# An eight-layer attention and feed-forward kernel on eight cores: products of zeros at other places, eight clamps moved, stationary values in three cross attentions, semaphores cleared without a second barrier, another opening of the first cross attention

## The chip, the cores and the metric

The kernel runs on one Trainium2 chip, on eight of its cores (two dies of four). One launch computes the whole output. The metric is the device time of the slowest core in microseconds (us), and the time shown is the median of several executions.

The engines are called PE (TensorE, matrix products), DVE (VectorE), ACT (ScalarE), POOL (GpSimd) and SP (SyncE, which here issues transfers). PE writes to PSUM, which has eight banks of 512 float32 columns; the other operands lie in SBUF.

## The reference

x has four sequences of 512 tokens with 256 features, and ctx_768 has 64 context tokens of 192 features for each sequence. Four layers follow one another; each is a cross attention and a feed-forward block, each on a LayerNorm of x, added to x:

```python
x = x + L0_xattn(layernorm(x), ctx)   # 16 heads of 64
x = x + L0_ffn(layernorm(x))          # two linear layers, each with 3 gated low-rank adapters
x = x + L1_xattn(layernorm(x), ctx)   # 8 heads of 32, biases
x = x + L1_ffn(layernorm(x))          # quantised linear, depthwise convolution, silu, quantised linear
x = x + L2_xattn(layernorm(x), ctx)   # 16 heads of 16, then relu MLP 256-512-256
x = x + L2_ffn(layernorm(x))          # 6 layers of local attention (window 64) and a gated MLP
x = x + L3_xattn(layernorm(x), ctx)   # 16 heads of 16
x = x + L3_ffn(layernorm(x))          # shared expert plus 2 of 8 routed experts
```

The cross attention is the usual one:

```python
q, k, v = x @ Wq + bq, y @ Wk + bk, y @ Wv + bv          # split into heads
attn = softmax(einsum("bhqd,bhkd->bhqk", q, k) * scale)
out = einsum("bhqk,bhkd->bhqd", attn, v) @ Wo + bo
```

## The kernel before

Each core holds half of one sequence, 256 tokens of its own, and computes the other half (its neighbour's) besides, up to the local attention's last need of it. So a section works on two chunks of 256 tokens, b = 0 and b = 1, but l3x, which has one. x lies by feature: 2 x 128 features on the partitions, tokens along a row.

The program is a row of sections: start, l0x, l0f, l1x, l1f, l2x, l2f, l3x, l3f, store; x is cross attention and f the feed-forward part, so l2f is the six-layer transformer. A section has one instruction stream for each engine, and inside it the engines wait for one another by semaphores. `Section.block` (L91 to L100) ends a section: all engines meet, POOL clears the section's semaphores, and all engines meet a second time (`all_engine_barrier`, L97). There are nine such boundaries.

`keep_warm` (L103) issues products of zeros, 128x512 in bfloat16, which no result uses; the table WARM says how many stand at which place. LayerNorm (L109 to L158) takes the mean by a product with a constant matrix (L131), centres on DVE (L143), squares on ACT (L152), takes the variance by a product (L137), forms 1/std by Ln and Exp on ACT (L156, L158) and scales on DVE (L148).

`cross_attention` (L418) serves l0x, l1x, l2x and l3x. The order on each engine is a list of steps written out by hand: an opening (`pe_lead`, `dve_lead`, `act_lead`, L537 to L543), a common lead with the queries and the score products for the maximum, then `heads(b)` and `tail(b)` for each chunk. For a pair of heads j, PE forms the transposed scores ("exact" L655 and "shift" L660), ACT the exponentials (L885), and `value` (L671 to L682) multiplies: the exponentials, 128 keys x 128 tokens, are the stationary operand, loaded for each of two halves of the tokens, and the values with a column of ones for each head (34 or 66 columns) move. The result lies by token. DVE takes the reciprocal of the denominators (L811) and multiplies (L818); in the tail PE transposes the result (L691), ACT copies it and adds the bias bv (L876), and PE multiplies by the output matrix (L707, or L719 and L727 where an MLP follows).

l0x is larger (16 heads of 64, "SPLIT"): the normed x and the query weights are split into a rounded high and a bfloat16 low part, so that each product is three (L41, L42, L43). The query weights' parts are made by ACT (L897) and DVE (L838), those of x by ACT (L900) and DVE (L841). PE's opening there is mean, 15 products of zeros, keys, variance, keys, values of the context (`val_in`, L600), then the queries. POOL splits the output weights (L567, L569) and then the next section's weights (`MoleWeights.split`, L237 and L239, twice each).

In l0f (`mole`, L2693) the down products of chunk 1 are followed by the gates' chain on DVE (L2880 to L2892). Between them stand eight clamps of l1f's weights on DVE (L308, `clamp_piece`), one after each down product's own DVE work. POOL makes the rounded part of the hidden layer (L2752) and casts two masks of the later transformer (L2754, L2755).

## Time and profile before

| what | value |
|---|---|
| executions, us | 1060.96, 1055.14, 1055.88 (median 1055.88) |
| the profiled execution's own time, us | 1058.82 |
| its span on the slowest core (core 5), us | 1057.0 |
| spans of the eight cores, us | 1043.7 to 1057.0 |
| mean granted TensorE clock of the cores | 0.955 to 0.968 |
| busy share of core 5 | PE 92%, DVE 58%, ACT 47%, POOL 40% |
| sections on core 5, from the first product on, us | l0x 6, l0f 98.9, l1x 158.2, l1f 195.8, l2x 244.1, l2f 303.0, l3x 990.4, l3f 1021.0 |

The span runs from the first to the last instruction of the slowest core; 1.8 us of the execution's time lie around it. "Granted clock" is the TensorE clock in each stretch as a part of 2.4 GHz: 1.00 is 2.4 GHz, 0.50 is 1.2 GHz, and a value between is a stretch that held both. A matmul of float32 operands appears as two records, so x4 can be two products.

### The profile page before, as it was taken

How to read it: one execution, taken by the hardware profiler on the slowest of the kernel's cores; microseconds unless marked ns; L12 is line 12 of the kernel's file. 1: busy time of each engine (PE TensorE's matmuls, PEld its weight loads, DVE VectorE, ACT ScalarE, POOL GpSimd, SP SyncE). 2: the span in 40 equal slices, each digit the busy share in tenths (PEclk: the TensorE clock that was granted, in tenths of full speed). 3: DMA queues.
4: the chain of work that ended last, by engine and by line, in shares of the span. 5: the costliest groups of instructions: out<-in, count | busy, mean ns of one | idle time of the engine just before them, and what ended most of it. 6: DMA issues, size and time to landing. Idle time of an engine off the chain costs nothing. (4 is left out here: it accounts for less than half of the span.)

```text
span 1057.0 us, 22694 instructions; the slowest of 8 cores (1043.7 to 1057.0 us)
## 1 busy us (share of the span) xinstructions
PE 977.2 (92%) x9129; PEld 675.5 (64%) x9129; DVE 611.6 (58%) x1422; ACT 492.0 (47%) x1039; POOL 427.6 (40%) x404
## 2 busy tenths in 40 slices
PE   8799879898989999999999999999998999899887
PEld 4476656534755777676757677775867676656555
DVE  4443674576336575757576576747664767553632
ACT  2233212342235565647564575646564765453132
POOL 0800230206506555619371566528372853460000
PEclk8899988999889999999999999999999999899799
DMA  8201500004012232222422333122513341333000
GB/s 215 75 2 50 175 1 1 1 1 121 22 40 51 72 94 81 71 65 51 130 60 47 77 98 118 31 66 57 145 41 88 81 129 51 85 79 88 1 1 11
DMA packets 57444, 70.66 MB, mean 67 GB/s; under 512 B 19136, under 2 KB 39548, under 8 KB 57084
## 3 DMA queue, kind: packets, MB, share of 16 engines
q1 hardware_dynamic: 57340, 69.21, 24.2%
q8 instruction: 73, 1.20, 0.5%
q14 instruction: 31, 0.25, 0.1%
HBM read 58.28 MB, written 0.26 MB: 55 GB/s over the span
## 5 line engine op out<-in xcount | busy, mean ns | idle before, releaser
L41 PE MATMUL l2f_ps<-l2f_in_wqkv,l2f_xs 128*128 128x512 f32 x272 | 153.8, 565 | 0.5 <-DVE l2f_sin_part L2308 0.4
L2501 POOL TENSOR_TENSOR l2f_w_low<-l2f_in_weight_slots,l2f_w 128x512 bf16<-128x512 f32 (+4 forms) x84 | 66.9, 807 | 161.0 <-ACT l2f_w L2592 160.8
L2488 POOL TENSOR_TENSOR l2f_by_token<-l2f_by_token,l2f_sin_part 128x512 f32<-128x512 f32 x90 | 114.8, 1283 | 28.2 <-DVE l2f_sin_part L2308 28.1
L2501 POOL TENSOR_TENSOR l2f_in_wqkv_low<-l2f_in_weight_slots,l2f_in_wqkv 128x512 bf16<-128x512 f32 x60 | 76.5, 1288 | 90.6 <-ACT l2f_in_wqkv L2592 90.3
L42 PE MATMUL l2f_ps<-l2f_in_wqkv_low,l2f_xs 128*128 128x512 bf16 x272 | 106.3, 391 | 0.0
L43 PE MATMUL l2f_ps<-l2f_in_wqkv,l2f_xs_low 128*128 128x512 bf16 x272 | 105.7, 389 | 0.0
L42 PE MATMUL l2f_ps<-l2f_lows,l2f_w 128*128 128x256 bf16 (+10 forms) x374 | 100.3, 270 | 0.0
L2496 POOL TENSOR_TENSOR l2f_by_token<-l2f_by_token,l2f_rnorm 128x512 f32<-128x512 f32 x90 | 92.5, 1044 | 8.3 <-ACT l2f_rnorm L2550 7.2
L2157 PE MATMUL l2f_ps<-l2f_qT,l2f_wo 128*128 128x256 f32 (+1 forms) x384 | 87.2, 378 | 3.7 <-ACT l2f_qT L2587 2.1
L2304 DVE TENSOR_TENSOR l2f_by_token<-l2f_ps,l2f_in_rotary 128x512 f32<-128x512 f32 x90 | 61.6, 684 | 46.7 <-ACT l2f_qk_squares L2534 45.9
L41 PE MATMUL l2f_ps<-l2f_xn_high,l2f_w 128*128 128x256 f32 (+7 forms) x242 | 80.3, 350 | 0.4 <-DVE l2f_lows L2370 0.4
L2157 PEld LDWEIGHTS l2f_ps<-l2f_qT,l2f_wo 128*128 128x128 f32 x384 | 70.5, 202 | 14.0 <-ACT l2f_qT L2587 2.8
L2534 ACT ACTIVATE l2f_qk_squares<-l2f_ps 128x512 f32<-128x512 f32 x90 | 53.6, 595 | 51.6 <-PE l2f_ps L43 48.2
L2320 DVE TENSOR_REDUCE l2f_max_by_token<-l2f_ps 128x4 f32<-128x512 f32 (+1 forms) x96 | 57.4, 639 | 27.6 <-PE l2f_ps L2059 27.6
L2379 DVE SCALAR_TENSOR_TENSOR l2f_ps<-l2f_ps,l2f_b,l2f_gate 128x256 f32<-128x256 f32 (+7 forms) x66 | 30.0, 455 | 69.9 <-ACT l2f_gate L2613 69.7
L41 PEld LDWEIGHTS l2f_ps<-l2f_in_wqkv,l2f_xs 128*128 128x128 f32 x272 | 51.6, 190 | 28.3 <-issue 3.6
L42 PEld LDWEIGHTS l2f_ps<-l2f_in_wqkv_low,l2f_xs 128*128 128x128 bf16 x272 | 26.4, 97 | 65.4 <-issue 62.3
L43 PE MATMUL l2f_ps<-l2f_xn_high,l2f_w_low 128*128 128x256 bf16 (+7 forms) x242 | 63.4, 263 | 0.0
L2327 DVE RECIPROCAL l2f_recip<-l2f_ps 128x4 f32<-128x4 f32 (+1 forms) x96 | 16.8, 175 | 79.0 <-PE l2f_ps L2127 79.0
L2308 DVE TENSOR_TENSOR l2f_sin_part<-l2f_ps,l2f_in_rotary 128x512 f32<-128x512 f32 x90 | 61.1, 679 | 0.0
L2309 DVE TENSOR_REDUCE l2f_sumsq<-l2f_qk_squares 128x8 f32<-128x512 f32 x90 | 60.7, 674 | 0.0
L2024 PE MATMUL l2f_ps<-ident,l2f_by_token 128*128 128x128 f32 x360 | 54.4, 276 | 4.3 <-POOL l2f_by_token L2496 2.8
(488 smaller groups left out, 2283.6 us busy)
## 6 DMA issues: line engine op xcount, KB each, us to landing
l2f_in_weight_slots<-in_L_ffn_Wqkv SPq DMA_DIRECT2D x72, 256.0 KB, 3.3
l2f_v_by_window<-l2f_v_by_window SPq DMA_DIRECT2D x40, 260.0 KB, 3.9
l2f_in_weight_slots<-in_L_ffn_W SPq DMA_DIRECT2D x36, 256.0 KB, 2.9
l2f_wo<-in_L_ffn_Wo SPq DMA_DIRECT2D x6, 1024.0 KB, 6.1
l2f_in_rotary<-in_rotary SPq DMA_DIRECT2D x6, 512.0 KB, 5.5
l0f_in_w<-in_L_ffn_W SPq DMA_DIRECT2D x2, 1024.0 KB, 11.9
l1f_in_weights<-in_L_ffn_w SPq DMA_DIRECT2D x2, 1024.0 KB, 9.2
l0x_in_wq<-in_L_xattn_w_q SPq DMA_DIRECT2D x1, 1024.0 KB, 8.9
```

Of the source, the lines that this page charges most:

```text
L41: pe.matmul(out, weights[0].bitcast(F32R), moving[0].bitcast(F32R), start=start, stop=False)
L42: pe.matmul(out, upper(weights[0]), moving[1], start=False, stop=False)
L43: return pe.matmul(out, weights[1], upper(moving[0]), start=False, stop=stop)
L2024: ins = pe.transpose(ps[:, bank, c * P:(c + 1) * P], qk_tok[:, t % 2, u * BANK + c * P:u * BANK + (c + 1) * P], K.ident[:, :])
L2157: ins = pe.matmul(ps[:, Y_BANK, m * T + first:(m + 1) * T], wo[:, p, m * P:(m + 1) * P], qT[:, p, first:T], start=p == 0 and m == 0, stop= ...
L2304: dve.tensor_tensor(to, part, cos, ALU.mult)
L2308: dve.tensor_tensor(sn, swapped, sin, ALU.mult).then_inc(qk_taken.sem, 1)
L2309: dve.tensor_reduce(ss[:, t, u, :], sq[:, n % 2, :].rearrange("p (h d) -> p h d", d=hd), AX.X, ALU.add).then_inc(sum_ready.sem, 1)
L2320: dve.tensor_reduce(top, tiles, AX.X, ALU.max).then_inc(rough_maxed.sem, 1)
L2488: pool.tensor_tensor(part, part, tsn[:, n % 2, :], ALU.add).then_inc(rope_ready.sem, 1)
L2496: pool.tensor_tensor(view, view, r, ALU.mult).then_inc(tok_ready.sem, 1)
L2501: pool.tensor_tensor(low, raw, w, ALU.subtract).then_inc(done.sem, 1)
```

## The change

It has five parts.

- **Semaphores.** The second meeting of all engines is gone. The semaphores that a section used are cleared at its end as before, but their numbers are given out again only after the next section's clear.
- **Values.** In l1x, l2x and l3x the values (128 keys x 64 or 32 columns, two heads) are stationary and the exponentials move, 256 tokens at once, so the result lies by feature. A second product with ones in place of the values gives each feature's denominator in the other half of the bank. ACT takes Ln and Exp(-1 times) of the denominators for each 128 features, and DVE multiplies once. The transposes, ACT's copies and the three zeros products ahead of the output product go. The bias bv becomes a 65th row of the context's second part: a row of ones in ctx, and bv in row 64 of wv, brought by two small transfers in place of one.
- **l0x's opening.** On PE the variance comes ahead of the keys and `val_in` after the queries and the mean of chunk 1; on DVE and ACT the norm's scale and split come ahead of the query weights. DVE's wait for the output bias moves from the first key to the first update. POOL waits for chunk 1's split before it splits l0f's weights.
- **Clamps.** The eight clamps go from l0f's second half to l1x's tail of chunk 0, four after each output step of DVE's list.
- **Zeros.** l0f: five products more ahead of chunk 1's variance, four ahead of its low-rank product, two ahead of the last turn. l3f: 7, 8 and 17 in place of 5, 6 and 8. At the ends of l0x, l0f, l1x, l2x and l3x four each, at l2f's end eight; l1f keeps its twelve.

The diff, cut to its core (the waits that follow from it, and the lines that call `keep_warm` at the end of l1f, l2f and l0f, are left out):

```diff
@@ -21,10 +21,13 @@
 CK = ((0, 128), (1, 64))
+ONE_ROW = 64
 EPS = 1e-5
...
-WARM = {"start": 10, "l0f": (4, 6, 7), "l1f": (4, 3, 3, 4, 6, 4, 4), "l3f": (5, 6, 8), "l0x": (2, 4, 3, 6, 4, 5, 15), "l1x": (3, 2, 2, 3, 3, 3), "l2f": (10, 6, 13), "l2x": (3, 2, 2, 3, 3, 3), "l3x": (3, 2, 2, 3, 3, 3)}
+WARM = {"start": 10, "l0f": (4, 6, 7, 5, 4, 2), "l1f": (4, 3, 3, 4, 6, 4, 4), "l3f": (7, 8, 17), "l0x": (2, 4, 3, 6, 4, 5, 15), "l1x": (3, 2, 2, 3, 3, 3),
+        "l2f": (10, 6, 13), "l2x": (3, 2, 2, 3, 3, 3), "l3x": (3, 2, 2, 3, 3, 3)}
+WARM_END = {"l0x": 4, "l0f": 4, "l1x": 4, "l1f": 12, "l2x": 4, "l2f": 8, "l3x": 4}
@@ -77,7 +80,8 @@
         self.nc, self.ctx, self.name = nc, ctx, name
-        self.signals = signals or ctx
+        self.retired = None if signals else ExitStack()
+        self.signals = signals or self.retired
         self.numbers = []
@@ -94,10 +98,20 @@
                 self.nc.gpsimd.sem_clear(range(own[first], own[end - 1] + 1))
-            self.nc.all_engine_barrier()
+            release_signals()
+            RETIRED.append(self.retired)
...
         return self.ctx.enter_context(self.nc.Block())
+
+
+RETIRED = []
+
+
+def release_signals():
+
+    while RETIRED:
+        RETIRED.pop().close()
@@ -506,7 +532,9 @@
             if ffn:
-                main = [("turn", b, 0), ("turn", b, 1)] + [("up", b, f) for f in range(HF)] + [("down", b, f) for f in range(HF)]
+                main = [("up", b, f) for f in range(HF)] + [("down", b, f) for f in range(HF)]
+            elif not SPLIT:
+                main = [("out", b, c) for c in range(NC)]
             else:
@@ -534,13 +562,13 @@
         if SPLIT:
-            pe_lead = [("mean", 0), ("warm", 0, FREE_BANK, WARM[name][6]), ("key", 0, 0), ("var", 0), ("key", 0, 1), ("val_in", 0)]
-            dve_lead = [("mean", 0), ("query_weights", 0, 0), ("scale", 0), ("query_weights", 0, 1), ("split", 0), ("key", 0, 0), ("key", 0, 1)]
-            act_lead = [("mean", 0), ("query_weights", 0, 0), ("query_weights", 0, 1), ("var", 0), ("split", 0), ("val_in", 0)]
+            pe_lead = [("mean", 0), ("warm", 0, FREE_BANK, WARM[name][6]), ("var", 0), ("key", 0, 0), ("key", 0, 1)]
+            dve_lead = [("mean", 0), ("scale", 0), ("split", 0), ("query_weights", 0, 0), ("query_weights", 0, 1), ("key", 0, 0), ("key", 0, 1)]
+            act_lead = [("mean", 0), ("var", 0), ("split", 0), ("query_weights", 0, 0), ("query_weights", 0, 1)]
         else:
...
         lead = [("warm", 0, FREE_BANK, W_XN)]
-        lead += [("query", 0, c) for c in range(NC)] + [("mean", 1)] * (B > 1)
+        lead += [("query", 0, c) for c in range(NC)] + [("mean", 1)] * (B > 1) + [("val_in", 0)] * SPLIT
         for n in range(NT * CH):
@@ -568,6 +596,8 @@
                 if split is not None:
+                    if SPLIT:
+                        pool.wait_ge(xn_split.sem, xn_split.at(1, 1))
@@ -671,6 +701,11 @@
                 pe.wait_ge(p_ready.sem, p_ready.at(b, j + 1))
+                if not SPLIT:
+                    c, rows = j // GP, slice(j % GP * 2 * hd, (j % GP + 1) * 2 * hd)
+                    pe.matmul(ps[rows, c, 0:T], vblk[:, j, :], prob[:, j % 4, :], start=True, stop=True)
+                    pe.matmul(ps[rows, c, T:2 * T], own[:, :], prob[:, j % 4, :], start=True, stop=True).then_inc(o_ready.sem, 1)
+                    return
                 if j >= 2:
@@ -761,20 +801,27 @@
                     down(b, *at)
+            keep_warm(K, pe, ps[:, QUERY_BANK, :], WARM_END[name])
...
             dve.memset(vblk[:, :, :], 0.0)
+            if not SPLIT:
+                dve.memset(own[:, :], 0.0)
             dve.memset(mT[:, :], 0.0)
...
             dve.tensor_copy(negpair[0:16, :, :], K.negident[:, :].rearrange("h (j e) -> h j e", e=1).broadcast_to([16, 16, KEYS]))
-            dve.memset(vblk[0:KEYS, :, hd:hd + 1], 1.0)
-            dve.memset(vblk[KEYS:P, :, OW - 1:OW], 1.0).then_inc(vclear.sem, 1)
+            if SPLIT:
+                dve.memset(vblk[0:KEYS, :, hd:hd + 1], 1.0)
+                dve.memset(vblk[KEYS:P, :, OW - 1:OW], 1.0).then_inc(vclear.sem, 1)
+            else:
+                dve.memset(own[0:KEYS, 0:hd], 1.0)
+                dve.memset(own[KEYS:P, hd:2 * hd], 1.0).then_inc(vclear.sem, 1)
...
                 dve.wait_ge(k_ready.sem, n + 1)
-                if n == 0:
+                if n == 0 and biased:
                     dve.wait_ge(vec_loaded.sem, W.n_vectors)
@@ -800,6 +847,11 @@
                                   AX.X, ALU.max).then_inc(s_max.sem, 1)
+
+            def value_by_feature(b, c):
+
+                dve.wait_ge(rec_ready.sem, rec_ready.at(b, c + 1))
+                dve.tensor_tensor(oT[:, c, :], ps[:, c, 0:T], rec[:, c, :], ALU.mult).then_inc(o_norm.sem, 1)
@@ -852,10 +907,17 @@
                     dve.tensor_copy(mT[0:H, :], ps[0:H, 7, 0:T]).then_inc(mt_taken.sem, 1)
-                elif what == "value":
+                elif what == "value" and SPLIT:
                     value(b, *at)
+                elif what == "value" and at[0] % GP == GP - 1:
+                    value_by_feature(b, at[0] // GP)
                 elif what == "update":
                     update(b)
+                if what == "out" and b == 0:
+                    share = -(-len(between) // NC)
+                    for work, n in spare[:share]:
+                        work(dve, n)
+                    spare = spare[share:]
@@ -867,15 +929,19 @@
                     src = ps[half, V_BANK:V_BANK + VB, 0:VW].rearrange("p a (j g e) -> p (a j) g e", g=2, e=hd)
-                    ins = act.activation(vblk[half, :, g * (hd + 1):g * (hd + 1) + hd], src[:, :, g, :], ACT.Copy)
+                    first = g * OW // 2
+                    ins = act.activation(vblk[half, :, first:first + hd], src[:, :, g, :], ACT.Copy)
                 ins.then_inc(v_taken.sem, 1)
...
                 act.wait_ge(ot_ready.sem, ot_ready.at(b, c + 1))
-                if biased:
-                    act.activation(oT[:, c, :], ps[:, 2 + c % 2, 0:T], ACT.Identity, bias=bv[:, c:c + 1]).then_inc(ot_taken.sem, 1)
-                else:
-                    act.activation(oT[:, c, :].bitcast(F32R), ps[:, 2 + c % 2, 0:T], ACT.Copy).then_inc(ot_high.sem, 1)
+                act.activation(oT[:, c, :].bitcast(F32R), ps[:, 2 + c % 2, 0:T], ACT.Copy).then_inc(ot_high.sem, 1)
+
+            def denominators(b, c):
+                act.wait_ge(o_ready.sem, o_ready.at(b, GP * (c + 1)))
+                act.activation(lden[:, c, :], ps[:, c, T:2 * T], ACT.Ln).then_inc(log_den.sem, 1)
+                act.wait_ge(log_den.sem, log_den.at(b, c + 1))
+                act.activation(rec[:, c, :], lden[:, c, :], ACT.Exp, scale=-1.0).then_inc(rec_ready.sem, 1)
@@ -2719,15 +2788,16 @@
-        W_VAR, W_XN, W_UP = WARM["l0f"]
+        W_VAR, W_XN, W_UP, W_VAR_NEXT, W_LOW_NEXT, W_TURN = WARM["l0f"]
         order = [("mean", 0), ("warm", UP_BANK, W_VAR), ("var", 0), ("scale", 0), ("warm", UP_BANK, W_XN), ("low", 0, 0), ("warm", UP_BANK, W_UP)]
...
             order += [("up", b, c) for c in range(4, 8)] + [("lora", b, 1)]
-            order += [("mean", b + 1)] * more + [("down", b, c) for c in range(4)] + [("var", b + 1)] * more
+            order += [("mean", b + 1)] * more + [("down", b, c) for c in range(4)] + [("warm", LOW_BANK, W_VAR_NEXT), ("var", b + 1)] * more
             order += [("parts", b), ("down", b, 4), ("low", b, 1)] + [("scale", b + 1)] * more
-            order += [("down", b, c) for c in range(5, 8)] + [("turn", b, 1)] + [("low", b + 1, 0)] * more
+            order += [("down", b, c) for c in range(5, 8)] + [("warm", UP_BANK, W_TURN)] * (1 - more) + [("turn", b, 1)]
+            order += [("warm", UP_BANK, W_LOW_NEXT), ("low", b + 1, 0)] * more
             order += [("lora2", b), ("update", b)] + [("wmean", b)] * more
@@ -2911,8 +2982,6 @@
                     bitnet_in.scale_piece(dve, *at)
-                elif what == "down" and b == 1:
-                    bitnet_in.clamp_piece(dve, *at)
                 elif what == "update":
```

PE's opening of l0x, the rows from the products of zeros on, before:

```order
L131 MATMUL l0x_ps<-x,mean_matrix 128x256 x2
L106 MATMUL l0x_ps<-zeros 128x512 x15
L591 MATMUL l0x_ps<-ctx,l0x_in_wk 128x64 x8
L137 MATMUL l0x_ps<-l0x_squares,mean_matrix 128x256 x2
L591 MATMUL l0x_ps<-ctx,l0x_in_wk 128x64 x8
L600 MATMUL l0x_ps<-l0x_in_wv,ctx 128x512 x4
L106 MATMUL l0x_ps<-zeros 128x512 x2
L41 MATMUL l0x_ps<-l0x_xn_high,l0x_wq_high 128x256
```

and with the change, to the first queries, and then from the last query to the second group of score products:

```order
L145 MATMUL l0x_ps<-x,mean_matrix 128x256 x2
L120 MATMUL l0x_ps<-zeros 128x512 x15
L151 MATMUL l0x_ps<-l0x_squares,mean_matrix 128x256 x2
L621 MATMUL l0x_ps<-ctx,l0x_in_wk 128x64 x16
L120 MATMUL l0x_ps<-zeros 128x512 x2
L44 MATMUL l0x_ps<-l0x_xn_high,l0x_wq_high 128x256
...
L46 MATMUL l0x_ps<-l0x_xn_high,l0x_wq_low 128x256
L145 MATMUL l0x_ps<-x,mean_matrix 128x256 x2
L630 MATMUL l0x_ps<-l0x_in_wv,ctx 128x512 x4
L671 MATMUL l0x_ps<-l0x_kblk,l0x_qT 128x128 x8
L120 MATMUL l0x_ps<-zeros 128x512 x4
```

The variance (L137, now L151) went ahead of all keys, and the four val_in products (L600, now L630) stand behind the queries and the mean of chunk 1, directly ahead of the score products.

DVE at the end of l0f, the last chunk's low parts, clamps and gates, before:

```order
L301 TENSOR_SCALAR l1f_in_weights<-l1f_in_weights,l1f_in_weight_scale 128x512 x4
L2905 TENSOR_TENSOR l0f_hidden_low<-l0f_hidden,l0f_hidden_high 128x256 x4
L308 TENSOR_SCALAR l1f_in_weights<-l1f_in_weights 128x512 x5
L2880 TENSOR_REDUCE l0f_lowrank<-l0f_ps 128x64
L2881 TENSOR_REDUCE l0f_gate_max<-l0f_lowrank 128x2
L2882 TENSOR_TENSOR l0f_gates<-l0f_lowrank,l0f_gate_max 128x6
L2884 TENSOR_REDUCE l0f_gate_sum<-l0f_gates 128x2
L2885 RECIPROCAL l0f_gate_sum<-l0f_gate_sum 128x2
L2887 SCALAR_TENSOR_TENSOR l0f_gates<-l0f_gates,l0f_gate_sum 128x6
L2892 TENSOR_TENSOR l0f_gated<-l0f_lowrank,l0f_gates 128x4x24 x2
L308 TENSOR_SCALAR l1f_in_weights<-l1f_in_weights 128x512 x3
L2920 SCALAR_TENSOR_TENSOR x<-l0f_ps,l0f_in_b,x 128x256 x2
```

and with the change, where the clamps' new place in l1x follows:

```order
L2976 TENSOR_TENSOR l0f_hidden_low<-l0f_hidden,l0f_hidden_high 128x256 x4
L2951 TENSOR_REDUCE l0f_lowrank<-l0f_ps 128x64
L2952 TENSOR_REDUCE l0f_gate_max<-l0f_lowrank 128x2
L2953 TENSOR_TENSOR l0f_gates<-l0f_lowrank,l0f_gate_max 128x6
...
L854 TENSOR_TENSOR l1x_outT<-l1x_ps,l1x_recip 128x256
L848 TENSOR_REDUCE l1x_max_by_token<-l1x_ps 128x8 x2
L327 TENSOR_SCALAR l1f_in_weights<-l1f_in_weights 128x512 x8
L909 CAST l1x_max_by_head<-l1x_ps 8x256
L880 SCALAR_TENSOR_TENSOR x<-l1x_ps,l1x_in_bo,x 128x256 x2
```

The reduction of the gates' products (L2880, now L2951) follows the last low part directly. In l1x eight clamps (L327) stand between the reduction of the next chunk's score maximum and the cast that PE's next shift product waits for (L909).

PE in the last heads and the tail of l2x, chunk 1, before:

```order
L679 MATMUL l2x_ps<-l2x_vblk,l2x_prob 128x34 x4
L655 MATMUL l2x_ps<-l2x_qT,l2x_kblk 128x256 x2
L660 MATMUL l2x_ps<-l2x_max_by_head,l2x_negpair 128x256 x2
L679 MATMUL l2x_ps<-l2x_vblk,l2x_prob 128x34 x8
L106 MATMUL l2x_ps<-zeros 128x512 x3
L691 MATMUL l2x_ps<-ident,l2x_out_by_token 128x128 x4
L106 MATMUL l2x_ps<-zeros 128x512 x3
L719 MATMUL l2x_ps<-l2x_outT,l2x_in_w 128x256 x8
L727 MATMUL l2x_ps<-l2x_hid,l2x_in_w 128x256 x8
```

and with the change:

```order
L706 MATMUL l2x_ps<-l2x_prob,l2x_vblk 32x256
L707 MATMUL l2x_ps<-l2x_prob,l2x_ones_of_head 32x256
L706 MATMUL l2x_ps<-l2x_prob,l2x_vblk 32x256
L707 MATMUL l2x_ps<-l2x_prob,l2x_ones_of_head 32x256
L706 MATMUL l2x_ps<-l2x_prob,l2x_vblk 32x256
L707 MATMUL l2x_ps<-l2x_prob,l2x_ones_of_head 32x256
L706 MATMUL l2x_ps<-l2x_prob,l2x_vblk 32x256
L707 MATMUL l2x_ps<-l2x_prob,l2x_ones_of_head 32x256
L120 MATMUL l2x_ps<-zeros 128x512 x3
L759 MATMUL l2x_ps<-l2x_outT,l2x_in_w 128x256 x8
L767 MATMUL l2x_ps<-l2x_hid,l2x_in_w 128x256 x8
L120 MATMUL l2x_ps<-zeros 128x512 x4
```

Two head pairs that took four products of 34 columns, 128 stationary columns each, now take four of 256 columns with 32 stationary columns each, and neither transposes nor a second group of zeros stand ahead of the MLP's first product.

## Rows read from the trace of the kernel before

**Rows 1.** PE by stretch, core 5: from:to, length, PE busy (records), granted clock, DMA.

```profile
20.70:29.70 9.00, 9.00 (x11) 0.50 1.04 302
...
50.30:55.50 5.20, 5.20 (x23) 0.58 0.00 0
...
129.90:136.70 6.80, 6.80 (x31) 0.50 0.00 0
...
154.00:167.20 13.20, 10.92 (x29) 0.50 0.00 0
...
283.00:291.00 8.00, 8.00 (x39) 0.53 0.00 0
...
304.00:310.60 6.60, 5.74 (x14) 0.50 0.52 160
...
990.00:1000.10 10.10, 9.73 (x24) 0.50 0.00 0
```

**Rows 2.** Timeline of l0x's opening: start, length, engine, line, operation [idle before <-releaser].

```profile
10.73 1.89 PE L106 MATMUL l0x_ps<-zeros 128*128 128x512 bf16 x8
...
19.73 0.69 DVE L841 TENSOR_TENSOR l0x_xn_low<-l0x_squares,l0x_xn_high 128x512 bf16<-128x512 f32 x1
...
20.67 1.22 PE L600 MATMUL l0x_ps<-l0x_in_wv,ctx 128*128 128x512 f32 x1 [1.57 <-DMA l0x_in_wv<-in_L_xattn_w_v]
...
44.77 4.83 POOL L239 TENSOR_TENSOR l2f_in_wqkv_low<-l0f_in_w,l2f_in_wqkv 128x2048 bf16<-128x2048 f32 x1
...
45.94 4.22 DVE L841 TENSOR_TENSOR l0x_xn_low<-l0x_squares,l0x_xn_high 128x512 bf16<-128x512 f32 x1 [0.70 <-ACT l0x_xn_high L900]
...
50.30 0.55 PE L41 MATMUL l0x_ps<-l0x_xn_high,l0x_wq_high 128*128 128x256 f32 x1 [6.39 <-DVE l0x_xn_low L841]
```

**Rows 3.** Timeline at the boundary of l0x and l0f.

```profile
97.17 0.88 DVE L826 SCALAR_TENSOR_TENSOR x<-l0x_ps,l0x_in_bo,x 128x256 f32<-128x256 f32 x2 [1.07 <-PE l0x_ps L43]
...
98.87 0.98 PE L131 MATMUL l0f_ps<-x,mean_matrix 128*128 128x256 f32 x2 [1.74 <-PEq L97]
```

**Rows 4.** Timeline in the middle of l0f, chunk 0 to chunk 1.

```profile
121.89 1.13 PE L137 MATMUL l0f_ps<-l0f_squares,mean_matrix 128*128 128x256 f32 x4 [1.43 <-ACT l0f_squares L152]
...
122.95 1.07 PE L2784 MATMUL l0f_ps<-l0f_hidden,l0f_in_a_r 128*32 128x256 f32 x16
...
123.06 0.48 ACT L156 ACTIVATE l0f_rstd<-l0f_ps,eps 128x256 f32<-128x256 f32 x1 [1.22 <-PE l0f_ps L137]
...
128.99 0.38 PE L2774 MATMUL l0f_ps<-l0f_in_a_r,l0f_squares 128*128 128x27 f32 x2 [1.19 <-ACT l0f_gatedT L2947]
```

**Rows 5.** Timeline at the end of l0f.

```profile
148.33 2.09 POOL L2755 CAST key_masks<-l0f_key_masks_f 128x2048 bf16<-128x2048 f32 x1
...
148.59 3.45 DVE L308 TENSOR_SCALAR l1f_in_weights<-l1f_in_weights 128x512 f32<-128x512 f32 x5
...
152.59 0.17 DVE L2882 TENSOR_TENSOR l0f_gates<-l0f_lowrank,l0f_gate_max 128x6 f32<-128x6 f32 x1
...
154.11 0.69 PE L2791 MATMUL l0f_ps<-ident,l0f_gated 128*128 128x128 f32 x2 [3.91 <-DVE l0f_gated L2892]
```

**Rows 6.** Timeline: the cast in l1x's tail; values and the next products in l2x and l3x.

```profile
185.73 0.41 DVE L854 CAST l1x_max_by_head<-l1x_ps 8x256 bf16<-8x256 f32 x1 [2.72 <-PE l1x_ps L668]
...
264.19 0.98 PE L679 MATMUL l2x_ps<-l2x_vblk,l2x_prob 128*128 128x34 f32 x8
...
288.24 2.75 PE L679 MATMUL l2x_ps<-l2x_vblk,l2x_prob 128*128 128x34 f32 x12
...
293.93 3.62 PE L719 MATMUL l2x_ps<-l2x_outT,l2x_in_w 128*128 128x256 f32 x16
...
1013.01 1.11 PE L679 MATMUL l3x_ps<-l3x_vblk,l3x_prob 128*128 128x34 f32 x8 [0.18 <-DVE l3x_out_by_token L818]
...
1017.30 1.89 PE L707 MATMUL l3x_ps<-l3x_outT,l3x_in_wo 128*128 128x256 f32 x8
```

**Rows 7.** Timeline in l3f, the first product behind the top-two choice.

```profile
1032.48 0.41 PE L1323 MATMUL l3f_ps<-ident,l3f_weights 128*64 128x128 f32 x2 [2.11 <-DVE l3f_weights L1437]
```

60 lines of the change are left out of this document (43 added, 17 removed).

## The prediction

> **What bounds the kernel now.** I read the granted clock of PE by stretch first, then the timelines of the places that the change touches, and in them the idle time ahead of PE and its releaser. PE is busy for 92% of the span, so two things can be won: time in which PE waits, and time in which it works at 1.2 instead of 2.4 GHz. Seven stretches outside the transformer stand at a granted clock of 0.50 to 0.58, 58.9 us together [rows 1]. In four of them PE hardly pauses (busy equals length), so the clock itself is the bound; in those from 154, 304 and 990 us it also waits.
>
> The longest wait is in l0x: 6.39 us until PE may start chunk 1's queries, released by DVE's low part of x [rows 2]. That DVE instruction took 4.22 us, the same one 0.69 us for chunk 0. It started at 45.94 and ended at 50.16, and POOL's weight split L239, which reads SBUF too, ran from 44.77 to 49.60, so the one waited for the other. In l0f PE waits 1.43 and 1.19 us in the middle [rows 4], and 3.91 us at the end, for the gates' chain on DVE, which begins behind five clamps [rows 5].
>
> **Boundaries.** DVE's update ends at 98.05, PE starts at 98.87: 0.82 us [rows 3], and there are nine such places. One of two meetings and the clear leave the path; the other meeting and the jump stay. No row splits the gap, so each boundary gives between 0 and 0.82; I take half, 9 x 0.41 = -3.7 (0 to -7.4). The zeros added at section ends stand beside DVE's update, 0.88 for two [rows 3]: four zeros last 4 x 0.213 = 0.85, from eight in 1.89 with 0.40 for the last [rows 2]. Cost 0; at the lower clock, or for l2f's eight, up to 1 us stands out once or twice.
>
> **l0x's opening.** val_in waits 1.57 us for wv and starts at 20.67 [rows 2]; its eight records (four products) fill most of the stretch to 29.7, all at 0.50 [rows 1]. At 1.02 us a record that is 8.1 us, at full clock 4.05. Behind the queries it finds wv landed and PE long at work: -4.05. Of the wait some 0.9 goes, since DVE's xn_low, done at 20.42 before [rows 2], is now ahead of the query weights and the queries then wait for those. Sum -5.0; if the clock is low at the new place too, -0.9. The queries must still wait for the query weights' low parts, and ACT's copy of val_in's result now stands ahead of the score products, about 1.2 us, hidden before by the queries; I have left that inside the 0.9.
>
> POOL's split of l0f's weights now waits for chunk 1's own split, so that POOL is idle while DVE scales and splits chunk 1. The idle 6.39 goes, and l0f needs these weights only some 50 us later: -6.4. Behind the idle the clock stood at 0.58 for 5.2 us [rows 1]; at 1.00 they are 3.0: -2.2. What is late next: POOL's four instructions now lie beside chunk 0's heads, where DVE multiplies PSUM by SBUF; the blocked one had both inputs in SBUF [rows 2], so I take these as free. l0x: -13.6. The Trainium skill (page "SBUF — State Buffer", section "Who interferes with whom") names the same line: two SBUF inputs contend with a GpSimd instruction that reads SBUF, one outside the two-port modes does not; no row here shows the heads beside POOL.
>
> **l0f.** Five zeros (1.07) and four (0.85) fit the waits of 1.43 and 1.19 [rows 4], so they delay nothing. The stretch 129.9 to 136.7, 6.80 busy at 0.50 [rows 1], begins behind the second wait; at full clock 3.4 would go. I take -2.9, since ACT and DVE pace part of it (0 to -3.4).
>
> At the end the five clamps run from 148.59 to 152.04 [rows 5]. Without them the gates' chain could begin 3.4 us earlier. But its third instruction (L2882, two SBUF inputs) would meet POOL's cast of a mask, 148.33 to 150.42, as the first clamp did: four clamps need 152.04 - 150.42 = 1.62, so 0.40 each, and the first took the rest, 1.8. So if L2882 is held likewise, it moves from 152.59 to 150.42, -2.1; if not, -3.4. It has two SBUF inputs as xn_low, which was held [rows 2], and I take -2.1. The Trainium skill (same page and section) speaks for this too: by its rule the second to be issued waits to the end of the first, which speaks against the larger gain; the sum would be 1.3 lower without it. Two zeros ahead of the turn: -0.8 for the turn and the products behind it, 0.50 from 154 on [rows 1]; 0 if that fails. l0f: -5.8.
>
> **l1x.** From 154 to 167.2 PE is busy for 10.92 us at 0.50 [rows 1]. Full clock would take 5.5 off; ACT, DVE and the boundary stand between the products, so -3.0 (0 to -5.5). The eight clamps cost 8 x 0.40 = 3.2 ahead of the cast L854; DVE sat idle 2.72 there [rows 6], so +0.5 (up to +3.2 if the new tail leaves no idle).
>
> **Tails.** Before: values, zeros, transposes, ACT's copies, zeros, output. l3x: values end at 1014.12, output 1017.30 to 1019.19 [rows 6]. Now: values, Ln, Exp, one DVE multiply, output, whose first half (0.95) goes with the first 128 features. Ln took 0.48 in LayerNorm [rows 4]; with Exp alike and half of 0.88 for DVE [rows 3] the chain is 1.4. So 1014.12 + 1.4 + 0.95 = 1016.5: -2.7. The same in l1x, where the clock is full: -1.5. In l2x the MLP needs both halves: from 290.99 to 293.93 now 1.4: -1.5 [rows 6]. The multiply is a new wait on DVE, about 1 us for Ln and Exp; behind it in chunk 0 stand chunk 1's query copies, which PE needs only in the tail. bv's small transfers are issued a section ahead, and the row of ones is set in the start section: 0, since val_in waits for nothing in the later sections.
>
> **Values.** Sixteen times in the three sections two head pairs stand together. Before they took 0.98 us, 0.91 without the overlap [rows 6]. Now they are four products of 256 columns, 0.43 each by 1.89 for four [rows 6]. One behind another: 1.72, +0.8. But the products of different pairs write different stationary columns, and eight products with 32 such columns took 1.07 together [rows 4]: at that rate four take 0.53, -0.4. Two products of one pair must share columns, so the truth lies between; I take +0.25 (three of four in line, less what lies beside the next): +4.0, from -6 to +13.
>
> The 283 to 291 stretch in l2x, 8.00 us at 0.53 [rows 1], held values of 34 columns, 2.75 for six products [rows 6] against 0.98 for four. With 256 columns moving I expect full clock: 4.2, so -3.5 (0 to -3.8).
>
> **The rest.** Zeros at l2x's and l2f's ends: l2f's first stretch, 5.74 busy at 0.50 [rows 1], -1.6 (0 to -2.9); l3x's first, 9.73 busy, where DVE's 16 key instructions keep pace, -1.0 (0 to -4.9). l3f's extra thirteen zeros (2.8 us) lie in waits such as the 2.11 [rows 7]: 0, up to +2.8.
>
> **Sum.** -3.7 - 13.6 - 5.8 - (3.0 - 0.5 + 1.5) - (1.5 + 3.5) - 1.6 - (1.0 + 2.7) + 4.0 = -33.4. Against the profiled execution's 1058.82 that is 1025.4. This execution lies 2.9 above the median of the runs shown, 1055.88; against that it is 1022.5. I give 1023.
>
> **The rivals.**
> - *The clock stays low.* In every stretch zeros or denser products must keep it; if half of the clock's terms (4.05 + 2.2 + 2.9 + 0.8 + 3.0 + 3.5 + 1.6 + 1.0 + about 1 in l3x's tail = 20) fail, the sum is -23.4, 1032.5; if all, 1042.5. For: l1x's and l3x's starts show waits that the zeros do not fill [rows 1]. Against: the zeros in l0f's middle fit the gaps. Chance 0.20.
> - *The values' products run in line*, +0.8 a time: +13 in place of +4, 1031.5. For: two products share their columns. Against: 1.07 for eight [rows 4]. Chance 0.10.
> - *POOL's block moves on* to another DVE instruction in l0x, and 6.4 + 2.2 do not come: 1031. Against: the heads' multiplies read PSUM. Chance 0.07.
> - *More than forecast*: boundaries give the whole gap, the values overlap as in rows 4: -33.4 - 3.7 - 8 = -45, 1011. Chance 0.07.
> - *Slower.* The heads of the three cross attentions run in line and at 0.50: a time costs 3.4 for 0.91, +2.5, and the score products double, +0.9; 16 x 3.4 = 54, against 37 of other gains: 1072. It decides from 2.3 us a time. For: l2x's chunk 1 did run at 0.53. Against: those were 34 columns, and chunk 0 took 0.98 [rows 6]. Chance 0.03.
>
> **The numbers.** The forecast has 0.53. 1008 to 1038 takes in the first four cases but the tail of the clock's. A change under 0.5%, 5.3 us, cannot be told from none here. Over it on the fast side: 0.93; within: 0.04 (the clock's rival together with another); slower: 0.03.
>
> **What would show it.** val_in behind the queries at 1.00; no DVE instruction of 4 us before chunk 1's queries, and PE's idle there under 1 us; the gates' L2882 at the end of POOL's cast; boundary gaps near 0.4; two head pairs' values in 1.1 to 1.4 us; no stretch at 0.5 from 130 to 137 and 283 to 291, shifted by the gains. The prediction is wrong where l0x gives under 9 us, or the three cross attentions together lose.

## The result and the profile after

The changed kernel takes 1028.16 us (median of 4 executions, 1026.52 to 1030.36) against 1056.97 (4 executions, 1055.14 to 1060.96): a ratio of 0.9724, 95% interval 0.9689 to 0.9759. It is faster by 28.8 us; forecast were 33.4 and 1023 us, range 1008 to 1038. In some executions a few cores run at a lower clock whatever the kernel, mostly to be seen in the transformer l2f; so parts are compared here by the lengths of their sections, not by single times.

The head of the page of the kernel after:

```profile
span 1028.6 us, 22514 instructions; the slowest of 8 cores (1017.0 to 1028.6 us)
```

The cores' mean clocks rose from 0.955 to 0.968 to 0.977 to 0.990. Where the 26.6 us of the mean span went (1049.6 to 1023.0) shows in the lengths of the sections, from a section's first product to the next one's, taken from the timelines of all eight cores of both profiled executions (mean, us). The forecast of a section includes one boundary at 0.41 and its share of the +4.0 for the values:

| section | before | after | difference | forecast |
|---|---|---|---|---|
| l0x | 91.24 | 81.06 | -10.2 | -14.0 |
| l0f | 58.73 | 54.63 | -4.1 | -6.2 |
| l1x | 37.54 | 35.03 | -2.5 | -3.4 |
| l1f | 48.25 | 48.24 | 0.0 | -0.4 |
| l2x | 58.57 | 55.71 | -2.9 | -3.4 |
| l2f | 680.79 | 682.20 | +1.4 | -2.0 |
| l3x | 31.62 | 25.32 | -6.3 | -3.1 |
| l3f to the end | 36.62 | 34.75 | -1.9 | -0.4 |

PE by stretch, core 0 after, at the places of [rows 1] (from:to, length, PE busy, granted clock, DMA):

```profile
16.30:17.50 1.20, 1.20 (x5) 0.50 1.10 206
17.00:22.00 5.00, 4.67 (x20) 0.50 1.03 337
27.20:31.30 4.10, 4.10 (x9) 1.00 0.83 216
40.90:46.00 5.10, 5.10 (x41) 1.00 0.00 0
118.00:122.00 4.00, 3.88 (x19) 0.57 0.02 4
139.40:151.60 12.20, 11.90 (x37) 0.59 0.01 1
261.00:272.00 11.00, 10.93 (x70) 1.00 0.01 1
282.70:290.00 7.30, 5.19 (x22) 1.00 0.46 144
968.50:978.50 10.00, 8.39 (x31) 0.83 0.00 0
```

val_in (27.2), chunk 1's queries (40.9), l2x's chunk 1 (261) and l2f's start (282.7) stand at 1.00. Three stretches are still low: the end of l0x's keys and its first queries (16.3 and 17), l0f behind its middle (118) and l1x's start (139.4). l3x's start (968.5) is low in part, 0.83.

Timeline of l0x's opening after, core 0, against [rows 2]:

```profile
11.28 6.30 PE L621 MATMUL l0x_ps<-ctx,l0x_in_wk 128*128 128x64 f32 x32
...
27.15 4.18 PE L630 MATMUL l0x_ps<-l0x_in_wv,ctx 128*128 128x512 f32 x8
32.72 0.63 PE L671 MATMUL l0x_ps<-l0x_kblk,l0x_qT 128*128 128x128 bf16 x8 [1.39 <-ACT l0x_vblk L933]
...
40.03 0.69 DVE L896 TENSOR_TENSOR l0x_xn_low<-l0x_squares,l0x_xn_high 128x512 bf16<-128x512 f32 x1 [0.69 <-ACT l0x_xn_high L966]
...
40.80 3.60 POOL L256 TENSOR_TENSOR l2f_in_wqkv<-l0f_in_w,one 128x2048 fp32r<-128x2048 f32 x1 [11.01 <-DVE l0x_xn_low L896]
...
40.87 0.35 PE L44 MATMUL l0x_ps<-l0x_xn_high,l0x_wq_high 128*128 128x256 f32 x1
```

The sixteen key products of 64 columns (two records each) now stand in one row, 6.30 us. DVE's low part of chunk 1 takes 0.69 in place of 4.22, POOL starts behind it, and chunk 1's queries start at 40.87 with no wait, in place of 50.30. Ahead of the score products stands a new wait of 1.39 on ACT's copy of the values; it is in all eight cores, and behind it cores 0 and 5 work for some 3 us at 0.50.

The boundary of l0x and l0f, against [rows 3]:

```profile
85.63 0.88 DVE L880 SCALAR_TENSOR_TENSOR x<-l0x_ps,l0x_in_bo,x 128x256 f32<-128x256 f32 x2 [1.08 <-PE l0x_ps L46]
...
86.83 1.10 PE L145 MATMUL l0f_ps<-x,mean_matrix 128*128 128x256 f32 x4 [0.37 <-PEq L466]
```

From the update's end, 86.51, to PE 0.32 us, in place of 0.82. Ahead of the sections behind, from the last work of DVE or PE to PE's start, it is 0.30 to 0.64, in place of 0.78 to 1.23. The 0.64 is at l1f's end, where l1f's length did not change. Two rows of core 0 after and one of core 0 before (200.00) show what took l1f's part, and the last is PE's start of l2x after:

```profile
181.48 1.77 POOL L1048 TENSOR_TENSOR l1f_conv_diagonals<-ident,l1f_in_conv_w 128x256 f32<-128x256 f32 x3
182.85 0.68 DVE L1164 TENSOR_TENSOR l1f_largest<-l1f_largest,l1f_rstd 128x256 f32<-128x256 f32 x1 [1.12 <-ACT l1f_rstd L1300]
...
200.00 0.43 DVE L1096 TENSOR_TENSOR l1f_largest<-l1f_largest,l1f_rstd 128x256 f32<-128x256 f32 x1 [1.11 <-ACT l1f_rstd L1232]
...
225.89 1.10 PE L145 MATMUL l2x_ps<-x,mean_matrix 128*128 128x256 f32 x4 [0.64 <-PEq L995]
```

POOL clears the semaphores before it begins l1f's work, and now does so while the other engines are already at work: its first instruction there starts 0.26 us behind PE's (177.91 and 177.65), where it started with it before (194.79 and 194.81). So its diagonals end later, at 183.25, and a DVE instruction with two SBUF inputs takes 0.68 in place of 0.43 beside them, in all eight cores (0.67 to 0.68). This costs the 0.25 that the shorter gap at l1f's end (0.64 in place of 0.90) saves.

l0f's middle and end, against [rows 4, 5]:

```profile
108.89 1.13 PE L151 MATMUL l0f_ps<-l0f_squares,mean_matrix 128*128 128x256 f32 x4 [0.39 <-ACT l0f_squares L166]
...
115.97 1.05 PE L2844 MATMUL l0f_ps<-l0f_in_a_r,l0f_squares 128*128 128x27 f32 x8 [0.32 <-ACT l0f_gatedT L3016]
...
134.29 2.09 POOL L2825 CAST key_masks<-l0f_key_masks_f 128x2048 bf16<-128x2048 f32 x1
...
135.18 1.21 DVE L2953 TENSOR_TENSOR l0f_gates<-l0f_lowrank,l0f_gate_max 128x6 f32<-128x6 f32 x1
...
137.74 0.44 PE L2861 MATMUL l0f_ps<-ident,l0f_gated 128*128 128x128 f32 x2 [1.20 <-DVE l0f_gated L2963]
...
139.45 1.89 PE L120 MATMUL l0f_ps<-zeros 128*128 128x512 bf16 x4
139.56 0.88 DVE L2989 SCALAR_TENSOR_TENSOR x<-l0f_ps,l0f_in_b,x 128x256 f32<-128x256 f32 x2 [1.87 <-PE l0f_ps L2901]
...
141.63 2.04 PE L145 MATMUL l1x_ps<-x,mean_matrix 128*128 128x256 f32 x4 [0.30 <-PEq L2762]
```

The zeros fill most of the two waits in the middle (0.39 and 0.32 are left). The third gates' instruction, L2953, was 0.17 before; it is held 1.21 us and ends at 136.39, with POOL's cast (134.29 + 2.09 = 136.38). PE waits 1.20 for the turn in place of 3.91. The four zeros at the end run at half clock, 1.89 us to 141.34, while DVE's update is done at 140.44: they keep PE from the meeting for 0.9 us.

The clamps' new place in l1x, and the values of l2x and the tail of l3x, against [rows 6]:

```profile
166.75 2.76 DVE L327 TENSOR_SCALAR l1f_in_weights<-l1f_in_weights 128x512 f32<-128x512 f32 x8
169.43 0.41 DVE L909 CAST l1x_max_by_head<-l1x_ps 8x256 bf16<-8x256 f32 x1
...
169.89 0.28 PE L690 MATMUL l1x_ps<-l1x_max_by_head,l1x_negpair 128*128 128x256 bf16 x1 [1.06 <-DVE l1x_max_by_head L909]
...
245.50 0.63 PE L706 MATMUL l2x_ps<-l2x_prob,l2x_vblk 128*32 128x256 f32 x4
245.96 0.61 PE L707 MATMUL l2x_ps<-l2x_prob,l2x_ones_of_head 128*32 128x256 f32 x4
...
989.48 0.65 PE L707 MATMUL l3x_ps<-l3x_prob,l3x_ones_of_head 128*32 128x256 f32 x3
...
990.72 1.92 PE L745 MATMUL l3x_ps<-l3x_outT,l3x_in_wo 128*128 128x256 f32 x8
```

Two head pairs take 245.50 to 246.57 = 1.07 us (forecast 1.23, before 0.98). The single records behind these rows begin in twos, one of each pair, at 245.50, 245.74, 245.96 and 246.18, with 0.01 us between the two: the pairs run side by side, and the two products of one pair in line. In l3x the output product begins 0.6 us behind the last values (989.48 + 0.65 = 990.13), where it was 3.2 behind them. In l3f the wait of [rows 7], 2.11 us, is now 0.17 in core 0.

### The profile page after: what moved, and what is told of

Same layout as the page of the kernel before. It is cut to its first block and busy times, and to the rows that moved or that the text cites. A ratio compares the mean times of both kernels' runs of the same rounds, so it can differ in the third digit from the quotient of the medians.

```text
span 1028.6 us, 22514 instructions; the slowest of 8 cores (1017.0 to 1028.6 us)
## 1 busy us (share of the span) xinstructions
PE 961.1 (93%) x9094; PEld 656.9 (64%) x9146; DVE 597.1 (58%) x1372; ACT 495.2 (48%) x1049; POOL 428.3 (42%) x404
## 5 line engine op out<-in xcount | busy, mean ns | idle before, releaser
L45 PE MATMUL l2f_ps<-l2f_in_wqkv_low,l2f_xs 128*128 128x512 bf16 x246 | 96.0, 390 | 0.0
L2225 PE MATMUL l2f_ps<-l2f_qT,l2f_wo 128*128 128x256 f32 (+1 forms) x384 | 84.0, 367 | 2.1 <-ACT l2f_qT L2656 2.1
L2603 ACT ACTIVATE l2f_qk_squares<-l2f_ps 128x512 f32<-128x512 f32 x90 | 53.5, 594 | 50.9 <-PE l2f_ps L46 45.7
L2225 PEld LDWEIGHTS l2f_ps<-l2f_qT,l2f_wo 128*128 128x128 f32 x384 | 67.4, 192 | 12.1 <-ACT l2f_qT L2656 2.8
L44 PEld LDWEIGHTS l2f_ps<-l2f_in_wqkv,l2f_xs 128*128 128x128 f32 x272 | 51.6, 190 | 29.1 <-issue 4.2
```

The lines of the kernel that those rows point to most:

```text
L44: pe.matmul(out, weights[0].bitcast(F32R), moving[0].bitcast(F32R), start=start, stop=False)
L45: pe.matmul(out, upper(weights[0]), moving[1], start=False, stop=False)
L2225: ins = pe.matmul(ps[:, Y_BANK, m * T + first:(m + 1) * T], wo[:, p, m * P:(m + 1) * P], qT[:, p, first:T], start=p == 0 and m == 0, stop= ...
```

## The experiments

All start from the changed kernel. Section lengths are means over eight cores of the profiled execution. Kernels in which a section's own code is the same still differ there: l0x is 79.3 to 81.1, l0f 53.1 to 54.7, l1x 34.3 to 36.5, l2x 54.6 to 56.0; l3x (25.3) and l3f (34.7) differ by 0.1 or less. A difference inside such a spread is not shown by the section's length alone. l2f, whose work no experiment edits, is 678 to 688, so whole times tell little here:

| kernel | executions, us |
|---|---|
| the changed kernel | 1030.36, 1026.52, 1028.82, 1027.5 |
| opening undone | 1032.35, 1031.95, 1052.86, 1052.46 |
| POOL's wait taken out | 1049.48, 1044.57, 1045.5 |
| old order, POOL's wait kept | 1045.13 |
| clamps back in l0f | 1022.98 |
| zeros as before | 1028.28, 1042.36, 1048.97, 1046.01 |
| l0f's middle zeros out | 1026.3, 1137.36, 1032.86, 1028.82 |
| values by token | 1050.33, 1051.43, 1049.14, 1157.92 |
| second meeting back | 1052.28, 1032.47, 1083.41, 1032.81 |
| better version, first step | 1037.93, 1022.03, 1036.37, 1019.98 |

**The opening undone** (the old three lists, val_in in the lead, POOL's wait out):

```diff
-            pe_lead = [..., ("var", 0), ("key", 0, 0), ("key", 0, 1)]
+            pe_lead = [..., ("key", 0, 0), ("var", 0), ("key", 0, 1), ("val_in", 0)]
-        lead += [("query", 0, c) for c in range(NC)] + [("mean", 1)] * (B > 1) + [("val_in", 0)] * SPLIT
+        lead += [("query", 0, c) for c in range(NC)] + [("mean", 1)] * (B > 1)
-                    if SPLIT:
-                        pool.wait_ge(xn_split.sem, xn_split.at(1, 1))
```

> The changed kernel with the old opening of l0x (the three lists, val_in ahead of the queries) and without POOL's wait for chunk 1's split. Theory A, the opening and POOL's wait gave what l0x gained: l0x lasts 9 to 10.5 us longer in the mean of the cores (81.1 now, 91.2 before), PE idles 4 to 6 us again ahead of chunk 1's queries, time +9 to +10. Rival B, most of it came from elsewhere (the boundaries, the start section): under +5.

l0x is 90.56 in place of 81.06: the opening is worth 9.5, and with the boundary (0.5, below) that is nearly all of l0x's 10.2. PE idles 2.1 to 4.8 us ahead of chunk 1's queries, where 4 to 6 was expected, and the shortest execution is 5.4 over the changed kernel's shortest, not 9 to 10: l2f was 3.7 shorter. Two more kernels split the opening.

**POOL's wait alone taken out:**

```diff
-                    if SPLIT:
-                        pool.wait_ge(xn_split.sem, xn_split.at(1, 1))
```

> The changed kernel, POOL no longer waiting for chunk 1's split. Theory A, POOL's four instructions then run from about 31 to 48 us and hold DVE's scale and low part of chunk 1, which stand at 42 and 43 us: one or both take 3 to 5 us in place of 0.69, PE idles 3 to 5 us ahead of chunk 1's queries, l0x +3.5 to +5 (81.1 now). Rival B, the new order alone moved the two clear of POOL: l0x within 1 us.

l0x 87.22, +6.2, more than either theory had. Timeline of core 0, where the block is back:

```profile
37.95 3.60 POOL L256 TENSOR_TENSOR l2f_in_wqkv<-l0f_in_w,one 128x2048 fp32r<-128x2048 f32 x1
...
38.52 3.58 DVE L162 TENSOR_TENSOR l0x_squares<-l0x_centered,l0x_rstd 128x512 f32<-128x512 f32 x1
...
41.63 4.84 POOL L258 TENSOR_TENSOR l2f_in_wqkv_low<-l0f_in_w,l2f_in_wqkv 128x2048 bf16<-128x2048 f32 x1
...
42.80 4.22 DVE L894 TENSOR_TENSOR l0x_xn_low<-l0x_squares,l0x_xn_high 128x512 bf16<-128x512 f32 x1 [0.70 <-ACT l0x_xn_high L964]
...
47.16 0.55 PE L44 MATMUL l0x_ps<-l0x_xn_high,l0x_wq_high 128*128 128x256 f32 x1 [6.39 <-DVE l0x_xn_low L894]
```

Both DVE instructions with two SBUF inputs are held: each ends 0.55 us behind POOL's (41.55 and 42.10, 46.47 and 47.02). In the changed kernel POOL's splits lie beside the heads, where DVE's multiply of PSUM by SBUF takes 0.42 us, and 0.42 again later with POOL idle (all sixteen in core 0). Both halves agree with the Trainium skill (page "SBUF — State Buffer", section "Who interferes with whom"), which names two SBUF inputs on DVE against a GpSimd instruction that reads SBUF, and lets the first one finish.

**The old order with POOL's wait kept** (the lists of the first experiment, the wait left in):

> The changed kernel with the old order of the opening (three lists, val_in ahead of the queries), but POOL waiting for chunk 1's split. Theory A, POOL's wait gives some 5 to 6 of the 9.5 us that l0x gained and the order the other 3.5 to 4.5: l0x 84.5 to 86. Rival B, either alone gives nearly all: l0x under 82 (POOL's wait) or over 89 (the order).

l0x 85.37, +4.3. So POOL's wait is worth 5.2 (old order, 90.56 to 85.37) to 6.2 (new order), and the order 3.3 (87.22 against 90.56) to 4.3. With POOL's wait, in either order, PE idles ahead of chunk 1's queries in no core and the clock behind stands at 1.00; without it the idle time is back in every core and the low clock in all but one core of one kernel. So the 5.2 to 6.2 holds the idle time and the low clock behind it together.

**The clamps back in l0f:**

```diff
+                elif what == "down" and b == 1:
+                    bitnet_in.clamp_piece(dve, *at)
-            cross_attention(..., between=[(l1f_in.clamp_piece, n) for n in range(8)])
+            cross_attention(...)
```

> The changed kernel with the eight clamps back in l0f's second half. Theory A, they held the gates' chain: from the last low-rank parts (L2854) to the last turn (L2861) 8.3 us in place of 6.0, l0f +2.0 to +2.5 us (54.6 now in the mean of the cores), l1x -0.5 to -1.1, since PE waited 1.06 us for the cast behind the clamps. Rival B, POOL's cast of the mask holds the chain anyway: l0f under +0.7.

l0f 57.76 (+3.1), l1x 33.15 (-1.9): net the move is worth about 1.2 in these two sections. The one execution of this kernel, 1022.98 us, is shorter than all of the changed kernel's, since l2f was 4.2 and l0x, which the edit leaves alone, 1.8 shorter; so the gain of the move is read from the two sections and not from the time. Timeline of core 3 there:

```profile
136.06 2.09 POOL L2825 CAST key_masks<-l0f_key_masks_f 128x2048 bf16<-128x2048 f32 x1
...
136.32 3.45 DVE L327 TENSOR_SCALAR l1f_in_weights<-l1f_in_weights 128x512 f32<-128x512 f32 x5
...
141.85 0.69 PE L2861 MATMUL l0f_ps<-ident,l0f_gated 128*128 128x128 f32 x2 [3.54 <-DVE l0f_gated L2963]
```

The old wait is back, 3.54 with its two zeros, and in l1x the wait of 1.06 us for the cast behind the clamps is gone: 33.15 is 1.0 under the shortest l1x of the changed kernel (34.13). The rest goes with the clock at its start: in the changed kernel l1x is 34.13 to 34.19 in the cores where it is low for some 2 us, and 35.8 to 36.0 in the others, where it is low for 7 to 8.

**The zeros as before:**

```diff
-WARM = {... "l0f": (4, 6, 7, 5, 4, 2), ... "l3f": (7, 8, 17), ...}
-WARM_END = {"l0x": 4, "l0f": 4, "l1x": 4, "l1f": 12, "l2x": 4, "l2f": 8, "l3x": 4}
+WARM = {... "l0f": (4, 6, 7, 0, 0, 0), ... "l3f": (5, 6, 8), ...}
+WARM_END = {"l0x": 0, "l0f": 0, "l1x": 0, "l1f": 12, "l2x": 0, "l2f": 0, "l3x": 0}
```

> The changed kernel with the products of zeros of the kernel before: none of the 11 added in l0f, none of the 13 in l3f, and none at the section ends (l1f keeps its 12). Theory A, the zeros hold the clock: the stretch in l0f behind chunk 1's variance is at 0.50 for some 6 us again, the starts of l2f and l3x are at 0.50 in most cores, l0f lasts 2 to 3 us longer in the mean of the cores (54.6 now), l2f's and l3x's starts 1 to 2 us each; in all +5 to +8 us. Rival B, the zeros only fill waits, and what holds the clock is that the boundaries are shorter and the values denser: every section within 0.5 us of the changed kernel, time within 2 us.

l1x +1.8, l3x +1.8, l3f +1.6, l0f -0.8, l0x -1.4, l2x -0.2: about 3 together, less than expected, and the shortest execution is 1.8 over the changed kernel's. l3x's start is at 0.50 for 10 us again in seven cores (in the changed kernel for 3 to 7 in five and not at all in three), and l3f is 1.6 to 3.3 longer in five cores, with a stretch at 0.50 from 12 or 13 us on, and the same in the other three. l1x's start, with the end of l0f, ran at 0.50 for some 10 us in all eight cores; in the changed kernel it does so in cores 0, 1, 5 and 7, and for some 3 us in the others. But l1x is 36.5 too in the kernel with the old order of l0x, which has all the zeros. The stretch in l0f's middle did not come back to 6 us: it is as short as with the zeros. l0f is shorter by about the 0.9 that its end's zeros cost above; l0x's 1.4 is hardly more than its spread.

**l0f's middle zeros alone taken out:**

```diff
-WARM = {... "l0f": (4, 6, 7, 5, 4, 2), ...}
+WARM = {... "l0f": (4, 6, 7, 0, 0, 2), ...}
```

> The changed kernel without the 5 and 4 products of zeros in l0f's middle, all else as it is. What is disputed is what these nine do: with them the second turn and the rest of chunk 0 are done at 36.1 us after the section's start in every core; without them, but without any other added zeros either, it was 36.1 too; without them in the first better version it was 37.2, with a stretch at 0.50 of some 6 us in place of 3.5. Theory A, they shorten the low stretch: turn at 37.2 to 37.4, l0f +1.1 to +1.3. Rival B, they only fill waits: 36.1, l0f within 0.2.

l0f 54.67, the same. Timeline of core 0:

```profile
108.33 1.13 PE L151 MATMUL l0f_ps<-l0f_squares,mean_matrix 128*128 128x256 f32 x4 [1.47 <-ACT l0f_squares L166]
...
115.41 1.05 PE L2844 MATMUL l0f_ps<-l0f_in_a_r,l0f_squares 128*128 128x27 f32 x8 [1.19 <-ACT l0f_gatedT L3016]
```

The two waits are back at their old size, and the low clock that follows is as short as with the zeros, 3.4 us in every core. So in this kernel the nine zeros only fill waits, as rival B had it. Times: ratio 0.9733 (0.9698 to 0.9767), no different from the changed kernel's.

**Values by token again** (the exponentials stationary; the bias stays in row 65):

```diff
-                if not SPLIT:
-                    pe.matmul(ps[rows, c, 0:T], vblk[:, j, :], prob[:, j % 4, :], start=True, stop=True)
-                    pe.matmul(ps[rows, c, T:2 * T], own[:, :], prob[:, j % 4, :], start=True, stop=True).then_inc(o_ready.sem, 1)
-                    return
...
-                main = [("up", b, f) for f in range(HF)] + [("down", b, f) for f in range(HF)]
+                main = [("turn", b, 0), ("turn", b, 1)] + [("up", b, f) for f in range(HF)] + [("down", b, f) for f in range(HF)]
```

> The changed kernel with the values' product of the kernel before in l1x, l2x and l3x (exponentials stationary, result by token, transposes, ACT's copies); bv stays in the 65th row. Theory A, the denser products hold the clock in l2x's chunk 1 and the tails are shorter: l2x +2.5 to +4 us and at 0.5 again for some 8 us in most cores, l3x +3 to +5, l1x +1 to +2; time +7 to +10. Rival B, the two products of 256 columns cost what the tail saves, and the clock is held by the zeros at other places: l2x within 1 us, at full clock in chunk 1; time within 3 us.

l3x +4.2, l2x +2.6, l1x +0.1: in l1x, where +1 to +2 was expected, the new product gives nothing. In l2x's chunk 1 every core again has a stretch of 3.4 to 10.2 us at 0.50, and in l3x's second half one of 6.8 to 10.2; in the changed kernel none has either.

**The second meeting back:**

```diff
             RETIRED.append(self.retired)
+            self.nc.all_engine_barrier()
```

> The changed kernel with the second meeting of all engines put back behind the clear. Theory A: PE's gap at a boundary is 0.8 in place of 0.32 to 0.37, +0.4 to +0.5 us in each section, also in l1f, which lasted the same before and after; time +3 to +4. Rival B, the next section's first product waits for something else anyway (DVE's memsets, the table load, PE's own zeros): under +1.5.

l0x +0.36, l1f +0.34, l2x +0.75, l3x +0.98, l3f +0.84; l1x +1.8 and l0f -0.6, where the clock at l1x's start differs. The gaps themselves tell more than the lengths. PE's start of l0f, core 0:

```profile
87.50 1.10 PE L146 MATMUL l0f_ps<-x,mean_matrix 128*128 128x256 f32 x4 [0.89 <-PEq L103]
```

The bracket was 0.37 with one meeting, so +0.52. The other gaps grow by 0.3 (l1f's end) to 0.9 (l2f's end), 0.57 in the mean of seven. So a second meeting costs a different time at each place. Of l3x's 0.98 the rest lies in cores 0, 1 and 3, where l3x's start is at 0.50 for 7 to 10 us; the other five are 0.4 to 0.6 longer. l3f's 0.84 lies behind its last DVE instruction (2.9 us to the span's end, now 3.7).

**A better version, first step.** The profile after shows three losses: the low clock at l0x's keys and first queries, the 1.39 us ahead of the score products, and l1x's start.

```diff
-WARM = {... "l0f": (4, 6, 7, 5, 4, 2), ...}
+WARM = {... "l0f": (4, 6, 7, 0, 0, 6), ...}
-            pe_lead = [..., ("var", 0), ("key", 0, 0), ("key", 0, 1)]
+            pe_lead = [..., ("var", 0), ("key", 0, 0), ("warm", 0, FREE_BANK, 7), ("key", 0, 1)]
-                        pe.wait_ge(v_taken.sem, 1)
...
+                if b == 0 and j == 0:
+                    pe.wait_ge(v_taken.sem, 1)
```

> The changed kernel with three edits: seven products of zeros between the two groups of keys in l0x (the clock fell there in all cores), the wait for ACT's copy of the values moved from the first score product to the first exact product (PE idled 1.39 us there), and in l0f the 5 and 4 zeros of the middle taken out and 6 in place of 2 ahead of the last turn. Theory A, zeros hold the clock where the product beside them is narrow: keys and queries at 1.00, l0x -3 to -5 us, l1x's start at 0.50 for 2 us in place of 10 in all cores, l0f -0.4, l1x -1; time -4 to -6. Rival B, the fall behind the keys does not come from their narrow products: l0x -1.2 only (the moved wait) or, with seven more zeros in a waiting PE, 0.

l0x 78.42 (-2.6, less than the 3 to 5 expected; two later kernels with the same two edits have 78.94 and 78.09, five without them 79.3 to 81.1), l1x 34.25, l0f the same. Timeline of core 0, val_in and the score products:

```profile
27.67 4.18 PE L630 MATMUL l0x_ps<-l0x_in_wv,ctx 128*128 128x512 f32 x8
31.78 0.64 PE L670 MATMUL l0x_ps<-l0x_kblk,l0x_qT 128*128 128x128 bf16 x8
```

The score products follow val_in at once, since only the first exact product now waits for the values (the bank they use). The clock still falls behind the keys in some cores: in these three kernels 9 of 24 cores have no low stretch in the opening, in eight kernels without the zeros none of 64 is without one. The two edits were not tried apart, so how much of the gain is the zeros' is not known. Ratio 0.9691 (0.9632 to 0.9751): not to be told from the changed kernel's by this interval.

**Second step, beside the changed kernel itself on one chip.** The clamps stand behind chunk 0's update in l1x, POOL's casts between l0f's chunks, and three zeros ahead of the last turn:

```diff
-                if what == "out" and b == 0:
+                if what == "update" and b == 0:
...
+                if b == 0:
+                    pool.wait_ge(constants_loaded.sem, 16 * 4)
+                    pool.tensor_copy(K.masks[:, :, :, :], masks[:, :, :, :])
+                    pool.tensor_copy(K.key_masks[:, :, :, :], key_masks[:, :, :, :])
```

> The changed kernel unaltered, a second time on a chip, as the measure for the run beside it: sections in the mean of the cores as in the first profile but where their clock varied: l0x 79.5 to 82, l0f 54 to 55, l1x 34.1 to 36, l3x 25.3; ratio to the kernel before 0.965 to 0.98.

> The first better version with two more edits: l1x's eight clamps behind the update of chunk 0 in place of ahead of the cast, and POOL's casts of the two masks between the chunks of l0f in place of behind the last; 3 zeros ahead of the last turn. Theory A: the gates' chain is held neither by clamps nor by the cast, from the last low-rank parts to the last turn 4.6 to 5.0 us in place of 6.0, l0f 53 to 53.5 us; l1x 33.1 to 33.3, since PE no longer waits 1.06 us for the cast; l0x 78 to 78.5 as in the first better version; 4 to 6 us under the changed kernel run beside it. Rival B: the casts now hold DVE's steps of chunk 1 in l0f's middle and l0f stays at 54.5; 3 to 4 us under.

The changed kernel: 1029.43 us, ratio 0.9762 (0.9745 to 0.9778). The second step: 1025.94 us, 0.9719 (0.9693 to 0.9744). That is 3.5 us less, as rival B had it, and not 4 to 6: l1x went to 33.84, not 33.2, and l0f stayed at 54.82, not 53.5: its low stretch behind the middle is 6.8 us and longer.

**Third step:** the second with five and four zeros in l0f's middle again.

> The second better version with the 5 and 4 products of zeros in l0f's middle put back. Theory A: the turn at 36.1 to 36.4, l0f 53.4 to 53.8 in the mean of the cores (54.8 in the second better version), l1x 33.2 to 34.2, l0x 78 to 79; 4 to 6 us under the changed kernel. Rival B: l0f as in the second better version, 3.5 us under.

1022.31 us (1020.13 to 1025.19), ratio 0.9678 (0.9655 to 0.9701), the lowest ratio of all, though its interval meets those of the first and second steps; on the same chip the changed kernel without the middle zeros has 0.9733. The second turn of l0f in core 0 (the first row), and in core 1 the turn with POOL's casts and the DVE instructions beside them:

```profile
111.03 0.44 PE L2861 MATMUL l0f_ps<-ident,l0f_gated 128*128 128x128 f32 x2
...
110.40 1.89 POOL L2824 CAST masks<-l0f_masks_f 128x2048 bf16<-128x2048 f32 x1 [5.35 <-DMA goes_on<-in_goes_on]
112.23 1.89 POOL L2825 CAST key_masks<-l0f_key_masks_f 128x2048 bf16<-128x2048 f32 x1
...
110.98 1.32 DVE L2953 TENSOR_TENSOR l0f_gates<-l0f_lowrank,l0f_gate_max 128x6 f32<-128x6 f32 x1
...
112.97 1.17 DVE L2958 SCALAR_TENSOR_TENSOR l0f_gates<-l0f_gates,l0f_gate_sum 128x6 f32<-128x6 f32 x1
...
114.65 0.44 PE L2861 MATMUL l0f_ps<-ident,l0f_gated 128*128 128x128 f32 x2 [2.22 <-DVE l0f_gated L2963]
```

In six cores l0f is 51.6 to 53.3, and in three of them the middle shows no low stretch at all. In cores 1 and 3 it is 57.0: PE waits 2.22 (core 3: 1.76) for the gates of chunk 0 ahead of the second turn, and the clock is low behind it for 6.8 to 10.2 us. POOL's casts hold that chain now: in core 1 two of its instructions, 0.17 each in core 0, end with the casts (112.30 and 112.29, 114.14 and 114.12). POOL waits there for a transfer, so the casts begin at 105.44 in core 0, clear of the chain, and at 110.40 in core 1, upon it. No run has a place for them that is clear in every core.

## Why the prediction came out as it did

The direction, the size of the whole (28.8 of 33.4 us) and the range hold. That the size does is in part luck: l0x, l0f and l2f gave some 9 us less than forecast, and l3x and l3f 4.7 more, mostly by clock that it had not counted. By its own steps:

- **Boundaries, -0.41 each.** The gap gave 0.50 behind l0x and between 0.3 and 0.9 at the others, 0.55 in the mean of seven. The term is a little small. l1f did not get shorter at all (48.25 and 48.24), for two reasons that the forecast did not have: the block by POOL's late diagonals, 0.25, and its own end, where the gap is 0.64. In the two kernels without POOL's wait in l0x that gap is 0.30 and l1f is 47.90; why POOL's wait changes a meeting so much later is not known.
- **l0x's opening, -13.6.** The largest miss: 9.5 when undone. Two steps failed. The first is the pair "-6.4" and "-2.2" for POOL's block and the clock behind it, 8.6 together. The mechanism was right, as both are gone in every core, but the two are worth 5.2 to 6.2. The 6.39 was read in core 5, and it was the longest of the eight: before the change the wait was 2.67 to 6.39, 4.7 in the mean, and two of the eight had 3 us at 0.50 behind it and one none, where core 5 had 7. The second is "-5.0" for the order, which gave 3.3 to 4.3. val_in ran at 1.00, but the forecast took the low clock to belong to val_in, and it went only in part: the cores had 10.2 to 20.4 us at 0.50 in the opening before, around val_in, and have 6.8 to 10.2 after, at the keys and the first queries. The order left the sixteen key products in one row; in all eight cores the clock falls inside that row, in which PE shows no idle time (in core 0 at 16.2, with no wait ahead of it either). And ACT's copy of the values, which was left "inside the 0.9", shows in full: 1.39 us in every core. The first better step takes back about 2 by mending these two.
- **l0f's middle, -2.9.** Failed. That the zeros fit the waits was right, that they keep the clock was not: without them the section is as long. The low stretch did shorten, from 6.8 us in six of the eight cores before (3.4 in one, none in one) to 3.4 in all, but it did so without the zeros too. What sets its length is not settled. Without the zeros the same waits, 1.47 and 1.19, stand ahead of a short stretch (middle zeros out) and of a long one (first better step); and from the second to the third better step, where the zeros alone differ, it went from 6.8 us and more in every core to 3.4 or nothing in six. In the changed kernel and those made from it the stretch is 3.4 where it begins 31.3 us or more behind the section's start, and 6.8 or more where it begins by 30.9, but for core 3 of the third step; what moves its beginning was not found.
- **l0f's end, -2.1 - 0.8.** L2953 was held exactly to the end of POOL's cast, as forecast, and the wait went from 3.91 to 1.20, two zeros included. Undoing the move cost 3.1 in l0f, against 2.1. But of the "0" for the zeros at the ends, this place shows 0.9: they run at half clock.
- **l1x, -4.0.** The clamps cost 1.06 against 0.5. At the start the clock is low for 2 us in four cores, but for 7 to 8 in the other four (before, 8.0 to 9.5 in all). The "-1.5" for the tail came to little: undoing the values costs 0.1 here, where the forecast has 0.5, its 1.5 less 1.0 for the values' own products.
- **Values, +4.0.** Sized too high: two pairs took 1.07 us, +0.09 in place of +0.25, so 16 times that is 1.4. It is two of four in line, and not three: the products of different pairs begin together. The rival with all in line (1.72) falls.
- **l2x, chunk 1's clock, -3.5.** It stands at 1.00. Undoing the values costs 2.6 in l2x; the forecast's clock, tail and products come to 3.0. In five cores the section lost part of it elsewhere: DVE's scale L162 (two SBUF inputs) took 1.35 to 1.61 us beside POOL's weight split L393, against 0.69 to 0.74 in the others, and PE waited 1.94 to 2.20 for it, and behind that wait the clock stood at 0.50 for some 3 us. In these cores (0, 2, 3, 4, 6) l2x is 56.5 to 56.8, in the other three, which have neither, 54.2. Before the change only core 3 had this block.
- **l3x, -3.7, and l3f, 0.** Both gave more: -6.3 and -1.9. Undoing the values costs 4.2 in l3x, undoing the zeros 1.8 in l3x and 1.6 in l3f. The tail came as forecast: the output begins 0.6 behind the values in place of 3.2. On top the clock rose: at l3x's start the low stretch went from 10.2 us and more in every core to 6.8 at most, none in three cores, for which the forecast had 1.0; that of 3.4 to 10.3 in its second half is gone in all, for which it had about 1. l3f's longer zeros keep the clock where it fell 13 us in (three cores before), and its boundary is worth 0.84; the forecast gave the zeros nothing.
- **l2f, -1.6.** The 6.8 us at 0.50 at its start, in seven cores before, are gone in all but core 1, which has 3.4 later, as forecast; but the section spread from 676 to 686 us between cores, so no gain can be read.

The measured time lies midway between the forecast and the clock's rival with half of its terms failed (1032.5). That rival came true in part (l0x, l0f's middle, l1x in half of the cores), while l3x ran the other way; POOL's block did not move on to the heads; the heads did not run slow.

The row for l2x's scale, PE's wait behind it and POOL's split, timeline of core 0 after:

```profile
232.30 1.26 POOL L393 TENSOR_TENSOR l2f_in_wqkv_low<-l2f_in_weight_slots,l2f_in_wqkv 128x512 bf16<-128x512 f32 x1
...
232.50 1.61 DVE L162 TENSOR_TENSOR l2x_squares<-l2x_centered,l2x_rstd 128x512 f32<-128x512 f32 x1
...
234.17 3.36 PE L655 MATMUL l2x_ps<-l2x_squares,l2x_in_wq 128*128 128x256 f32 x8 [2.20 <-DVE l2x_squares L162]
```

## What to carry to other kernels

When a wait or a low-clock stretch is removed by moving work, look at what then stands at the front: here the low clock went from val_in to the narrow key products ahead of it, and a copy that the queries used to hide became a wait. Read a wait's size in every core before it goes into a sum: the slowest core's 6.39 us stood for a mean of 4.7. A block between two engines is a matter of which instruction meets which, so a transfer of work on either engine (clamps, casts, splits) has to be followed to the instruction that it meets next, in every core. Products of zeros that fill a wait are worth what the clock behind them does, which one kernel without them tells; at a section's end they cost time when the clock is already low.

## What the runs showed of the hardware

- DVE instructions with two SBUF inputs that POOL held ended 0.55 us behind it with 128x512 operands (42.10 and 41.55, 47.02 and 46.47, 234.11 and 233.56), 0.28 behind it with 128x256 (183.53 and 183.25), and with it with 128x6 (136.39 and 136.38, 112.30 and 112.29).
- Two head pairs, four float32 products of 256 columns with 32 stationary columns each, took 1.07 us, where one such product with 128 stationary columns takes 0.43 to 0.44 and eight with 32 took 1.07 [rows 4]: the two pairs, which write different columns, began within 0.01 us of one another, and the two products of a pair, which write the same, 0.45 us apart.
- The clock fell to 0.50 in l0x while PE worked through the key products of 64 columns: in core 0 at 16.2, in products from 11.28 to 17.58 without a wait ahead of them or between them. With seven products of zeros between the two groups of keys, 9 of 24 cores have no low stretch there; without them none of 64.
- The low stretch in l0f's middle lasts 3.4 us in some kernels and 6.8 or more in others, behind the same waits.
- PE's gap around a meeting of all engines differs by place: 0.30 to 0.64 us with one meeting, 0.75 to 1.23 with two (the kernel before, and the second meeting put back).
